# Silu by ScalarE in the last expert stretch, a last norm by halves, and 14 matmuls ahead of the work

## The edit

In the last of the four stretches ScalarE computes Silu itself, and VectorE does one product in place of two. The last norm is taken in two halves of 256 tokens; variance to standard deviation goes by ScalarE's Sqrt and VectorE's reciprocal in place of GpSimd's power, and the engines that write the two output halves change places. The matmuls ahead of the work are 14 in place of 20. The order strings of all engines are laid anew for the last two stretches; of them the diff shows the parts for ScalarE and VectorE.

```diff
--- before.py
+++ after.py
@@ -85,7 +85,7 @@
 E_ORDER = (0, 2, 4, 6, 1, 3, 5, 7)
 BATCH_E = 4
 BY_POOL = ((2, 5, 7), (1, 3, 4, 6, 7))
-WARM, FILLERS = 20, 60
+WARM, FILLERS = 14, 60
 UNITS = L1_HEADS * SEQS
 HELD_P = 5
 
@@ -109,6 +109,11 @@
     return PHASES[i][0] == 1 and t == 0
 
 
+def last_phase(n):
+
+    return phase_of(n)[0] == len(PHASES) - 1
+
+
 def order_of_down(layer):
 
     first = DIVIDED[layer]
@@ -126,29 +131,29 @@
 ACT_ORDER = (
...
-    "CFCFWcQCcucQWCuccuQCucWucQFuCcucQcuuQcFcQucuccHucuFuHFuHuFFHuFXFuuFFuFFFXDFDFWFDqFWDqDDDFdqDddvqDdFd"
-    "vqDvdvdqvWDdvqdvdvqddvdqvdvdHvvdFvHvHvFFHFHvFFvvHFFFFHvFFHFFFFHFFHFFHHFHFHFHNNN"
+    "CFCFWcQCcucQWCuccuQCucWucQFuCcucQcuuQcFcQucuccHucuFuHFuHuFFHuFXFuWuFFuFFFDFDFXFDqFqDDDDFdqDdWdvqDdFd"
+    "vqDvdvdqvDdvqdvWdvqddvdqvdvdHvHvdFvHvFvFHFHvFFvvHFFFFHvFFFHFHFFFHFFHHFFHFNHFHNN"
 )
 DVE_ORDER = (
...
-    "CuLFFFLLuFuFFFFLFFFuFuFuFFFDFFFDFFFFFDFFDDFDhFhFFDDDhvFDDvFDhvDDFvDhDvFvDDvhDDvDhvDDDhvvDvDDhvDvDvvF"
-    "FFvFvFFFFFFFFvvvFFFFFFFFNFNFFLFFFFFFFFLFFFFLFFFFLFFLFFLFLFFLFFNNNNNN"
+    "CuLFFFLLuFuFFFFLFFFuFuFuFFFDFFFDFFFFFDFFDDhDFFhFFDDFDhvDDvFDhvDDvFvDhDvDDhvDDvDhvDDDhvDvvDDvhDFvDvvF"
+    "FFFvvFFFFFFFFvvvFFFFNFFNLFFLFFLFFLLFFLFFFLFLFFNNNNNN"
 )
...
@@ -204,6 +209,7 @@
         tri = part(l1_sb, SECOND, "tri").rearrange("p (a b) -> p a b", a=2)
         pe_k, b_k = part(late_sb, LATE, "spread")[:, 0:GT], sb("b_k", [P, 1])
         bias0_sb, half, warm = sb("bias0_sb", [P, L0_E]), sb("half", [P, TILES]), sb("warm", [P, TILES])
+        eps_sb = sb("eps_sb", [P, 1])
         ones, minus_one = sb("ones", [1, P], F32R), sb("minus_one", [P, 1])
         gate_row, gate_col = sb("gate_row", [SEQS, L0_HEADS]), sb("gate_col", [DEN, 1])
         wcol = sb("wcol", [DEN, SEQS])
@@ -298,6 +304,8 @@
         tr_ready, pt_ready, pv_done = sem("a1_probsT_psum"), sem("a1_probsT_ready"), sem("a1_values_done")
 
         y_ready, tok_ready, stats_ready = sem("n_y_ready"), sem("n_tok_ready"), sem("n_stats_ready")
+        mv_half, std_ready, last_shift_ready = sem("n_last_mv"), sem("n_last_std"), sem("n_last_shift")
+        eps_set = sem("n_eps_set")
         rstd_ready, shift_ready = sem("n_rstd_ready"), sem("n_shift_ready")
         z_ready, feat_ready, x_ready = sem("n_z_ready"), sem("n_feat_ready"), sem("n_x_ready")
         stored, last_z_ready = sem("out_stored"), sem("n_last_z_ready")
@@ -755,7 +763,10 @@
                         held = place(i, t, r) - len(F_RINGS[i])
                         if held >= 0:
                             before, half = product_at(i, held)
-                            pe.wait_ge(h_ready if half or merged(before) else s_ready, before + 1)
+                            if half or merged(before):
+                                pe.wait_ge(h_ready, before + 1)
+                            else:
+                                pe.wait_ge(th_ready if last_phase(before) else s_ready, before + 1)
                         elif i:
                             pe.wait_ge(h_ready, FIRST_TILE[i])
                         three_pass(f_bank(n, r)[:], ffn(ffn_hi, t, r), ffn(ffn_lo, t, r), xh, xl)\
@@ -1020,7 +1031,10 @@
                     if n >= HELD:
                         act.wait_ge(down_done, n - HELD + 1)
                     k = slice(0, L1_HID if merged(n) else P)
-                    nc.scalar.activation(hid[k, n % HELD, :], f_bank(n, 0)[k, :], ACT.Tanh, scale=0.5).then_inc(th_ready, 1)
+                    if last_phase(n):
+                        nc.scalar.activation(hid[k, n % HELD, :], f_bank(n, 0)[k, :], ACT.Silu).then_inc(th_ready, 1)
+                    else:
+                        nc.scalar.activation(hid[k, n % HELD, :], f_bank(n, 0)[k, :], ACT.Tanh, scale=0.5).then_inc(th_ready, 1)
                     yield
 
             def high_halves():
@@ -1059,12 +1073,19 @@
             def last_norms():
                 norm_normalise(NORM_F1[0], PROJ)
                 yield
+                act.wait_ge(eps_set, 1)
+                nc.scalar.activation(warm[:], eps_sb[:].broadcast_to(warm.shape), ACT.Sqrt)
+                act.wait_ge(shift_ready, NORM_F1[1])
+                for k in range(2):
+                    act.wait_ge(mv_half, k + 1)
+                    nc.scalar.activation(var_eps[:, 2 * k:2 * k + 2], mv[:, 2 * k:2 * k + 2, 1], ACT.Sqrt, bias=eps_sb[:])\
+                        .then_inc(std_ready, 1)
                 act.wait_ge(stored, 16)
-                act.wait_ge(shift_ready, NORM_F1[1] + 1)
-                for t in range(2, TILES):
-                    last = nc.scalar.activation(z_sb[:, t, :], SCORE[:, t * P:(t + 1) * P], ACT.Identity,
+                act.wait_ge(last_shift_ready, 1)
+                for t in range(2):
+                    last = nc.scalar.activation(z_sb[:, t, :], PROJ[:, t * P:(t + 1) * P], ACT.Identity,
                                                 scale=rstd[:, t:t + 1], bias=shift[:, t:t + 1])
-                last.then_inc(last_z_ready, 1)
+                last.then_inc(z_ready, 1)
                 yield
                 act.wait_ge(last_z_ready, 1)
                 act.dma_start(out[GT * GROUPS - SEQ:GT * GROUPS, :].rearrange("(t p) f -> p t f", p=P), z_sb[:, 2:TILES, :])\
@@ -1416,6 +1437,12 @@
                     k = slice(0, L1_HID if half else P)
                     h, ups = hid[k, n % HELD, :], f_bank(n, 0)[L1_HID:P, :] if half else f_bank(n, 1)[:]
                     dve.wait_ge(th_ready, n + 1)
+                    if last_phase(n):
+                        dve.wait_ge(up_ready, ups_through(n))
+                        nc.vector.scalar_tensor_tensor(out=h, in0=ups, scalar=2.0 if weighted(n) else 1.0, in1=h, op0=ALU.mult,
+                                                       op1=ALU.mult).then_inc(h_ready, 1)
+                        yield
+                        continue
                     nc.vector.scalar_tensor_tensor(out=h, in0=h, scalar=1.0, in1=f_bank(n, 0)[k, :], op0=ALU.add,
                                                    op1=ALU.mult).then_inc(s_ready, 1)
                     yield
@@ -1460,22 +1487,34 @@
                 dve.wait_ge(shift_ready, n)
                 for k in range(2):
                     dve.wait_ge(tok_ready, n + k + 1)
-                    for t in range(2 * k, 2 * k + 2):
+                    mine = range(2 * k, 2 * k + 2)
+                    for t in mine:
                         nc.vector.bn_stats(stats[:, t, :], (PROJ, SCORE)[k][:, t * P:(t + 1) * P])
-                    yield
-                aggregate()
-                yield
+                    dve.drain()
+                    for t in mine:
+                        last = nc.vector.bn_aggr(mv[:, t, 0:2], stats[:, t, :])
+                    last.then_inc(mv_half, 1)
+                    yield
+                dve.wait_ge(std_ready, 1)
+                nc.vector.reciprocal(rstd[:, 0:2], var_eps[:, 0:2])
+                dve.drain()
+                nc.vector.scalar_tensor_tensor(out=shift[:, 0:2], in0=mv[:, 0:2, 0], scalar=-1.0, in1=rstd[:, 0:2], op0=ALU.mult,
+                                               op1=ALU.mult).then_inc(last_shift_ready, 1)
+                dve.wait_ge(std_ready, 2)
+                nc.vector.reciprocal(rstd[:, 2:TILES], var_eps[:, 2:TILES])
+                yield
+                dve.drain()
                 dve.wait_ge(stored, 16)
-                dve.wait_ge(rstd_ready, n + 1)
-                for t in range(2):
-                    last = nc.vector.tensor_scalar(z_sb[:, t, :], PROJ[:, t * P:(t + 1) * P], mv[:, t, 0:1],
+                for t in range(2, TILES):
+                    last = nc.vector.tensor_scalar(z_sb[:, t, :], SCORE[:, t * P:(t + 1) * P], mv[:, t, 0:1],
                                                    rstd[:, t:t + 1], ALU.subtract, ALU.mult)
-                last.then_inc(z_ready, 1)
+                last.then_inc(last_z_ready, 1)
                 yield
 
             nc.vector.memset(z_sb[:, 0, :], 0.0).then_inc(set_up, 1)
             nc.vector.memset(half[:], -0.5).then_inc(set_up, 1)
             nc.vector.memset(minus_one[:], -1.0).then_inc(set_up, 1)
+            nc.vector.memset(eps_sb[:], EPS_LN).then_inc(eps_set, 1)
             nc.vector.memset(ones[:].bitcast(F32), 1.0).then_inc(set_up, 1)
             in_order(DVE_ORDER, dict(
                 A=a0_first(0), q=a0_first_q(0), m=a0_first_sums(0), g=gates(), a=a0_factors(0), x=a0_heads(0), B=a0_first(1), r=a0_first_q(1), n=a0_first_sums(1),
@@ -1554,9 +1593,8 @@
                     yield
 
             def last_norms():
-                for g in range(GROUPS):
-                    norm_rstd(NORM_F1[g])
-                    yield
+                norm_rstd(NORM_F1[0])
+                yield
 
             in_order(POOL_ORDER, dict(
                 A=attention0(0), m=a0_sums(0), n=a0_sums(1), B=attention0(1), C=attention1(0), D=attention1(1), F=weighting(), L=low_halves(), X=down_weights(), W=weights(),
```

(16 more changed lines are left out.)

## The program it belongs to

```python
h = jax.nn.silu(flat @ wg.T) * (flat @ wu.T)
return (acc + w[:, None] * (h @ wd.T), None)
...
out = out + shared            # shared: one more expert of 64 hidden columns, unweighted
...
m = jnp.mean(x, axis=axis, keepdims=True)
v = jnp.var(x, axis=axis, keepdims=True)
return (x - m) / jnp.sqrt(v + eps)
```

## Where the time went without the edit

| | value |
|---|---|
| median time | 323.13 us |
| profiled execution: its time, its span on the slowest core | 323.46 us, 321.6 us |
| PE busy | 308.7 us (96%) |
| DVE busy | 242.6 us (75%) |
| ACT busy | 173.0 us (54%) |
| POOL busy | 178.1 us (55%) |
| chain that ended last, by engine | PE 74%, DVE 15%, issue 3% |
| granted clock of TensorE, slowest core | 0.994 |

### One profiled run, no edit

The page is one execution under the profiler, slowest core; times in us unless marked ns, Lnnn a source line. Parts: engine busy times, 40 slices in busy tenths (PEclk is TensorE's granted clock), DMA queues, the critical chain, the costliest instruction groups (busy, mean ns, idle before and its releaser), DMA issues.

```text
span 321.6 us, 5350 instructions; the slowest of 8 cores (319.3 to 321.6 us)
## 1 busy us (share of the span) xinstructions
PE 308.7 (96%) x1593; PEld 237.6 (74%) x1593; DVE 242.6 (75%) x694; ACT 173.0 (54%) x424; POOL 178.1 (55%) x188
## 2 busy tenths in 40 slices
PE   8889999999999999999999999999999999999991
PEld 8657885658876677888988775568889877667760
DVE  1697996959789787974676799788766367898883
ACT  3336455653374346578878352556887745433441
POOL 0034467646863532768558360495586788359831
PEclk9999999999999999999999999999999999999997
DMA  3690233380320017220000000666110000066402
GB/s 80 184 355 1 67 99 85 65 253 10 82 85 0 0 38 185 110 67 0 2 1 2 1 0 8 156 202 184 35 35 3 0 2 0 8 182 215 128 1 65
DMA packets 13152, 24.08 MB, mean 75 GB/s; under 512 B 2036, under 2 KB 3444, under 8 KB 12868
## 3 DMA queue, kind: packets, MB, share of 16 engines
q1 hardware_dynamic: 12708, 23.41, 25.4%
q10 hardware_dynamic: 416, 0.33, 0.4%
HBM read 23.05 MB, written 0.69 MB: 74 GB/s over the span
## 4 chain that ended last, share of the span: by engine, by line
PE 74%; DVE 15%; issue 3%; ACT 2%; POOL 2%; DMA 2%; DVEq 1%; POOLq 0%; ACTq 0%
PE bank L336 14%; PE bank L338 14%; PE bank L337 14%; PE bank L799 8%; PE bank L730 4%; PE bank L718 3%; PE bank L823 2%; PE bank L690 2%; PE bank L732 2%; PE bank L555 2%; PE bank L617 2%; DMA raw<-in_w_l 2%; DVE hid L1419 1%; DVE scratch L1255 1%; POOL rstd L1493 1%
## 5 line engine op out<-in xcount | busy, mean ns | idle before, releaser
L1528 POOL TENSOR_TENSOR hid<-hid,row_w 128x512 f32<-128x512 f32 x63 | 83.8, 1344 | 38.0 <-DVE hid L1425 26.3
L1023 ACT ACTIVATE hid<-bank 128x512 f32<-128x512 f32 (+1 forms) x74 | 44.1, 598 | 69.8 <-PE bank L338 60.3
L336 PE MATMUL bank<-x_hi,ffn_hi 128*128 128x512 f32 x146 | 68.9, 472 | 0.2 <-DVE hid L1427 0.2
L1419 DVE SCALAR_TENSOR_TENSOR hid<-hid,bank 128x512 f32<-128x512 f32 (+1 forms) x74 | 50.4, 681 | 16.5 <-ACT hid L1023 16.2
L338 PE MATMUL bank<-x_hi,ffn_lo 128*128 128x512 f32 x146 | 57.5, 394 | 0.0
L337 PE MATMUL bank<-x_lo,ffn_hi 128*128 128x512 f32 x146 | 57.2, 392 | 0.0
L799 PE MATMUL bank<-hid,ffn_dn 128*128 128x512 f32 (+1 forms) x92 | 46.6, 595 | 0.0
L1425 DVE TENSOR_TENSOR hid<-bank,hid 128x512 f32<-128x512 f32 x64 | 43.9, 686 | 2.2 <-PE bank L338 1.0
L1516 POOL TENSOR_TENSOR scratch<-scratch 128x128 f32<-128x128 f32 x64 | 31.5, 517 | 25.4 <-DVE scratch L1399 25.3
L336 PEld LDWEIGHTS bank<-x_hi,ffn_hi 128*128 128x128 f32 x146 | 27.5, 188 | 15.3 <-issue 7.9
L337 PEld LDWEIGHTS bank<-x_lo,ffn_hi 128*128 128x128 f32 x146 | 27.6, 189 | 8.6 <-issue 5.0
(11 more groups left out here) (211 smaller groups left out, 656.9 us busy)
## 6 DMA issues: line engine op xcount, KB each, us to landing
row_w<-cw_dram SPq DMA_DIRECT2D x64, 128.0 KB, 3.5
raw<-in_w_ffn SPq DMA_DIRECT2D x18, 256.0 KB, 3.4
row_w<-cw_dram SPq DMA_DIRECT2D x16, 256.0 KB, 7.5
ffn_dn<-in_w_dn SPq DMA_DIRECT2D x1, 1280.0 KB, 10.6
raw<-in_w_l SPq DMA_DIRECT2D x3, 384.0 KB, 5.9
ffn_dn<-in_w_dn SPq DMA_DIRECT2D x1, 1088.0 KB, 14.1
late_sb<-in_late SPq DMA_DIRECT2D x1, 696.0 KB, 6.5
resid<-in_xT SPq DMA_DIRECT2D x2, 256.0 KB, 4.4
```

The lines of the kernel that those rows point to most:

```text
L336: nc.tensor.matmul(out_, w_hi, m_hi, start=start, stop=False, **more)
L1023: nc.scalar.activation(hid[k, n % HELD, :], f_bank(n, 0)[k, :], ACT.Tanh, scale=0.5).then_inc(th_ready, 1)
L1419: nc.vector.scalar_tensor_tensor(out=h, in0=h, scalar=1.0, in1=f_bank(n, 0)[k, :], op0=ALU.add, op1=ALU.mult).then_inc(s_ready, 1)
L1528: nc.gpsimd.tensor_tensor(h, h, row_w[:, row, :], ALU.mult).then_inc(w_ready, 1)
```

## Measured

The kernel now needs 0.98% less time.

The changed kernel takes 320.62 us (median of four, 319.86 to 320.9) against 323.76 us for the kernel before in the same comparison: ratio 0.9902, 95% interval 0.9875 to 0.9929, so 0.7 to 1.25% faster. The profiled execution took 319.86 us with a span of 318.1 us on the slowest core, core 1; before that span was 321.6 us, on core 1 too.

A forecast was written before the change was run, and what follows sets the result against it. The prediction took TensorE to bound the last expert stretch, busy for 44.84 of 45 us, so gains could come only before and behind it: 323.1 - 1.1 (start) - 1.2 (tail) = 320.8 us, range 319.7 to 322.4.

The forecast's parts named there:

- The start: Ahead of the first real products: 14 matmuls of zeros end near 7.2 instead of 8.7 us, counted as 1.1 us gained.
- The last stretch: Last expert stretch: TensorE is the bound, so one VectorE product fewer per tile and Silu's table switch count as zero.
- Silu on ScalarE removes time that costs nothing now: Last expert stretch: VectorE loses one product from each of 17 tiles, TensorE no work; counted as zero.
- The tail: Behind the last statistics: the norm by halves cuts 2.3 us to about 1.1, so the output leaves 1.2 us earlier.
- The way to end slower: Last expert stretch: new orders put TensorE ahead of unready operands; four waits of about 1 us give 325 us; slower 0.06.

## Looking back

### Why the prediction was right, and where it was not

The kernel became 0.98% faster (320.62 against 323.76 us, ratio 0.9875 to 0.9929); forecast were 320.8 us and a gain of 2.3 us. That the time came within 0.2 us is luck: the forecast started from 323.1 us, a median of three executions; with the fourth it is 323.76, and over 16 later ones 323.68. The gain was larger than forecast, 3.1 us, for one term of the sum was missing.

**Main cause.** Three gains of about 1 us each add up; with one part alone in the kernel before (14 matmuls of zeros, Silu, or the norm by halves) it took 322.58, 322.34 and 322.56 us, against 323.68. The largest is in the last expert stretch, which the prediction had put at zero: from the last attention product to the last down product the median core takes 54.30 us in place of 55.54, so 1.24 us less, because a wait of TensorE for an operand of VectorE's, 0.64 us on seven of eight cores, is gone, with smaller ones. The tail behind it takes 6.95 in place of 7.91 us, 0.96 less. At the start 14 matmuls of zeros in place of 20 let the first expert product begin 0.5 us earlier on the median core and 0.85 on the latest (four profiled kernels with each number, 32 cores each).

**The start (forecast 1.1 us).** Right in size and in kind. With 14 in place of 20 matmuls of zeros alone, the kernel took 322.58 against 323.68 us, 0.7 to 1.7 us less, and over all executions the median core's span fell by 0.88 us, the slowest core's by 0.93. What the prediction could not see from the slowest core's rows, where the pieces took 0.22 us up to 7.19 us, is that on other cores of the same execution they went over to 0.11 us from 3.96 us on, so that the first real products began anywhere between 6.89 and 8.48 us. Fewer matmuls move both ends of the spread: the zeros end between 7.12 and 8.72 us with 20 and between 5.80 and 7.40 with 14. Of these 1.3 us the traces show 0.5 to 0.85 at the first expert product; on the slowest core the products behind the zeros then wait for an operand until 7.54 us. The Trainium skill, page "TensorE: Matmul & The Clock Gate", section "What's actually happening", says that the number of matmuls at the low pace differs from run to run; the traces agree: of the same 40 pieces, core 1 ran 28, 22, 13 and 24 at 0.22 us in the four profiled kernels that start with 20.

**The last stretch (forecast 0).** This is the step that failed: "Silu on ScalarE removes time that costs nothing now", concluded from TensorE being busy for 44.84 and VectorE for 36.08 of 45 us. Those 45 us end at 300, and the stretch runs to 313.7 (core 1). At about 311 us TensorE waits for a low half, the remainder that VectorE computes for a down product that is done in three passes; this costs seven of the eight cores 0.64 us, and only 0.13 us the slowest, whose rows were read. In the 15 us up to 311.5 VectorE is busy for 14.21 us (core 3), 95% where the 45 us had 80%. Silu alone, in the old orders, brought VectorE to 10.15 of 15 us (core 0), the stretch to 54.55 us and the kernel to 322.34 against 323.68 us. The new orders alone (Tanh kept, other parts of the change in place) gave 54.67 us in the stretch and 320.69 us, against 320.62 for the changed kernel. Either one removes this late wait on every core; together they are worth 1.24 us, not 0.99 + 0.87, and the 0.6 us beyond the late wait lie in smaller steps. What the sum lacked is thus less a price for Silu, which beside the new orders doesn't show in the time, than one for new orders in a stretch that did have a wait.

Exchanging two VectorE steps in the full queue did nothing (55.53 us), so that one step was not the cause. VectorE's fullness alone is not either, for with the new orders and Tanh it is busy for 13.25 of the 15 us ahead of the last down product (median core), before for 13.38, and the late wait is gone. With Silu, whether the removed VectorE work or the shorter path of one tile counts stays open; no run separated the two. Which step of the new orders removes the wait was not taken apart; the one candidate tried, a change of number type fewer on TensorE, is worth nothing (54.32 against 54.30 us).

**The tail (forecast 1.2 us).** The mechanism held; the size was 0.96 us on the median core, with the norm by halves alone (322.56 against 323.68 us) as in the changed kernel. From the first addition behind the last down product to the issue of the last store the slowest core went from 5.11 to 3.97 us, 1.14 less, as forecast; 0.2 us were given back behind it, where the last store took 2.57 us from issue to the end of the span in place of 2.38. The two stores of the halves are now issued 0.16 us apart. The prediction took the whole gain at the issue for a gain at the end.

**The way to end slower.** The new orders might have put TensorE ahead of its operands. With Silu they hardly did: their last stretch varies by 0.5 us over the cores (54.28 to 54.76) where the old varied by 1.2. With Tanh kept they did on some cores, where the stretch took up to 55.67 us.

**Table loads.** The square root and Silu each cost one load of 1.28 us on ScalarE, at 308.23 and 269.2 us, both in idle time. The Trainium skill, page "ScalarE: Activation LUTs", section "Table sets: the hidden batching unit", says that cheap functions such as identity are in every set; the trace agrees, for the normalising behind the square root (at 314.51 us) has no load ahead of it.

### What to carry to other kernels

A busy share over 45 us says nothing of the 13 us behind them, nor of single steps within: before calling work on another engine free, cut the stretch into windows of 5 us, and look behind a TensorE that seems busy for the step between two products that is longer than the others of its kind. Look for it on several cores: here the slowest core hardly had the wait that seven others had. In this kernel the wait was in part moved when two steps were exchanged, and went when work was removed or by a whole new order, and the two gains didn't add. Where cores start unevenly, judge a change at the start by the spans of all cores over several executions, for one profile showed the median core gaining nothing where it gained 0.88 us; and judge a change in the tail by its end, not by the issue of its store.

### What the runs showed of the hardware

- Granted clock and pace differ in the first microseconds: in the kernel before, the matmuls of zeros went at 0.22 us a piece up to a time between 3.96 and 7.19 us that differs from core to core, then at 0.11 us (with 14, six of 32 cores were at 0.22 us to their last piece, begun at 6.97 us or just behind), while the windows give a granted clock of 1.00 (the full one of the two levels) throughout. Which of the two was in force then can't be told from the windows.
- A low half on VectorE, with two operands in SBUF, takes 0.67 us alone and 1.46 us when GpSimd has begun a multiplication of 1.28 us just before (on core 3 of the kernel before, GpSimd's from 305.39 and the low half from 305.76 us: it ends 0.55 us after GpSimd's does). The Trainium skill, page "SBUF — State Buffer", section "SBUF: two separate sides", says that a VectorE operation with two SBUF inputs and a GpSimd one that reads SBUF share a pair of ports as an exclusive lock, held for the whole instruction; the trace agrees with it, and in the other direction too: GpSimd's multiplication took 1.59 in place of 1.28 us where VectorE had begun a low half at 307.75.
- On ScalarE the first square root of the changed kernel began 0.02 us behind the end of its table load (308.23 + 1.28, then 309.53).
